# State products of a recurrent cell on GpSimd, tanh in PSUM, and the cell's sweeps over 1024 columns

### What does this kernel compute?

```
def step(S, inp):                     # S: 32 sequences x 4 blocks x 32 x 32
    ...                               # logits, k, v, beta, q of this time step
    uw = mask * softmax(logits); uw = uw / (uw.sum(-1, keepdims=True) + 1e-08)
    kn = k_t / (norm(k_t) + 1e-06)
    retrieved = einsum('bnij,bnj->bni', S, kn)
    delta = v_t - retrieved
    outer = delta[..., :, None] * kn[..., None, :]
    S_upd = tanh(beta_t[..., None] * S + outer)
    S_new = (1.0 - w) * S + w * S_upd          # w = uw[..., None, None]
    Sq = einsum('bnij,bj->bni', S_new, q_t)
    block_out = Sq * (Sq * sigmoid(Sq))
    return S_new, einsum('bn,bnd->bd', sm, block_out)

x = x + attention(layernorm(x))       # causal, 16 heads of 8
x = x + moe_mlp(layernorm(x))         # 8 experts of 256, gelu, top 2
x = x_before + cell(xn) + x
```

### What was edited?

It rewrites the second layer's stage. (1) GpSimd takes the product of the state with beta, the product with the query and three halving additions of that product (32 columns to 4), in each step; VectorE reduces the last 4 columns once for every four steps, and TensorE's identity matmuls are gone. GpSimd also takes parts of the next unit's preparation and of the block's normalizations. (2) The outer product, the addition, and tanh in place lie in PSUM, over 1024 columns in one instruction each; ScalarE forms (1-w) times the old state, over 1024 columns, and the update is one instruction. (3) PSUM for the transformer block shrinks from eight banks to five: score tiles run one after the other through two banks, with one bank for their transposes and one for the values' sums; a ninth column of ones in the values gives the row sums. (4) The next unit is prepared inside the steps of the unit before it, with two sets of buffers.

```diff
-            def scan_step(u, ch, st, beside):
...
-                m = ch.mark(V.tensor_tensor(v3(PRD), v3(St), bi(KN[:, st, :]), ALU.mult))
-                ch.done(V.tensor_tensor(v3(BS), v3(St), bj(BT[:, st, :]), ALU.mult))
...
-                for h in range(2):
-                    V.tensor_tensor(rows(ZB, h), rows(ZB, h), rows(BS, h), ALU.add).then_inc(sig["z_ready"], 1)
-                if st >= 1:
-                    products(u, st - 1)
...
+            def scan_step(ch, u, p, first, last, st):
+                g = u * STEPS + st
+
+                beside(ch, u, p, first, last, st, "A")
+                dve.wait_ge(sig["s_upd"], 2 * g + 2)
+                m = ch.mark(V.tensor_tensor(v3(PRD), v3(St), bi(KNP[:, st, :]), ALU.mult))
+                beside(ch, u, p, first, last, st, "B")
+                ch.reach(m)
+                m = ch.mark(V.tensor_reduce(ZH[0][:, 0:NS], v3(PRD), AX, ALU.add))
+                beside(ch, u, p, first, last, st, "C")
+                ch.reach(m)
+                ch.then(V.tensor_tensor(DEL, RB[p][:, st, NS:2 * NS], ZH[0][:, 0:NS], ALU.subtract))
+                m = ch.mark(V.tensor_tensor(v3(ZP), bj(DEL), bi(KNP[:, st, :]), ALU.mult))
+                beside(ch, u, p, first, last, st, "D")
+                ch.reach(m)
+                dve.wait_ge(sig["bs_ready"], g + 1)
+                V.tensor_tensor(ZP, ZP, BS, ALU.add).then_inc(sig["z_ready"], 2)
+                beside(ch, u, p, first, last, st, "E")
+                dve.wait_ge(sig["u_ready"], g + 1)
+                dve.wait_ge(sig["pq_done"], 1 + g)
+                dve.wait_ge(sig["th_done"], 2 * g + 2)
+                V.scalar_tensor_tensor(St, ZP, SMS[p][:, 4, st:st + 1], US,
+                                       ALU.mult, ALU.add).then_inc(sig["s_upd"], 2)
...
+            def scaled_state(T, p, st):
+
+                pool.wait_ge(sig["s_upd"], 2 * T + 2)
+                G.tensor_tensor(v3(BS), v3(St), bj(BT[p][:, st, :]), ALU.mult).then_inc(sig["bs_ready"], 1)
+
+            def queried(ch, T, g, p, st):
+
+                q = RB[p][:, st, 3 * NS:4 * NS]
+                if not isinstance(T, int) or T > 0:
+                    pool.wait_ge(sig["sq_parts"], T)
+                G.tensor_tensor(v3(PQ), v3(St), bi(q), ALU.mult).then_inc(sig["pq_done"], 1)
+                pool.wait_ge(sig["pq_done"], 1 + T + 1)
+                pq = v3(PQ)
+                ch.then(G.tensor_tensor(pq[:, :, 0:16], pq[:, :, 0:16], pq[:, :, 16:32], ALU.add))
+                ch.then(G.tensor_tensor(pq[:, :, 0:8], pq[:, :, 0:8], pq[:, :, 8:16], ALU.add))
+                if st % 4 == 0:
+                    pool.wait_ge(sig["sq_free"], g + 1)
+                G.tensor_tensor(SQ4[:, st // 4 % 2, st % 4, :, :], pq[:, :, 0:4], pq[:, :, 4:8], ALU.add)\
+                    .then_inc(sig["sq_parts"], 1)
...
+            def kept_state(T, p, st):
+
+                act.wait_ge(sig["s_upd"], 2 * T + 2)
+                nc.scalar.activation(US, St, ACT.Copy, scale=SMS[p][:, 6, st:st + 1]).then_inc(sig["u_ready"], 1)
...
+                    act.wait_ge(sig["z_ready"], 2 * T + 2)
+                    nc.scalar.activation(ZP, ZP, ACT.Tanh).then_inc(sig["th_done"], 2)
+                    after_tanh(u, p, first, last, st)
+                    if st < STEPS - 1:
+                        kept_state(T + 1, p, st + 1)
...
+            def transposes(u, s):
+                pe.wait_ge(sig["f_e"], u * N_SCORE + s + 1)
+                if s >= 1:
+                    pe.wait_ge(sig["f_pc"], u * N_SCORE + s)
                 for k in range(4):
...
+                    last = nc.tensor.transpose(A2[:, k * P:(k + 1) * P], PEX[:, s % 2, k * P:(k + 1) * P], ident)
                 last.then_inc(sig["f_t"], 1)
...
+                if st <= 7 and slot in "BDE":
+                    s = TILE_STEP * st + "BDE".index(slot)
+                    if (st, slot) == (4, "E"):
+                        attention_out(ch, u, 0)
+                    maxima(u, s)
```

More of the change, by code:

```diff
@@ L296, in t3 @@
+        DEL = NSC[:, 0, :]
+        KSQ = TB[:, :].rearrange("p (s j) -> p s j", j=NS)
+        SG = CMP[:, :, :].rearrange("p k n -> p (k n)")
+        A0, A1, A2, A3, A4 = (PB[k] for k in range(5))
+        ZP = PZ[:, :]
+        ZH = (PB[5], PB[6])
+        KNP = PB[7][:, :].rearrange("p (s j) -> p s j", j=NS)
+        TILE_STEP = 3
+        N_SCORE = 24
+        PAIRS = {12: 0, 13: 1, 15: 2, 16: 3, 18: 4, 19: 5, 21: 6, 22: 7}
         def t3(ap):
@@ L310, in bj, with b4, b16, tile_of @@
             return ap.unsqueeze(2).to_broadcast([P, NS, NS])
+        def b4(ap):
+            return ap.unsqueeze(2).to_broadcast([P, STEPS, NB])
+        def b16(ap):
+            return ap.unsqueeze(2).to_broadcast([P, STEPS, NS])
         def tilef(buf, u, i):
             return buf[:, bass.ds(u * TILES + i, 1), :].rearrange("p n d -> p (n d)")
+        def tile_of(s):
+            c, j = s // 3, s % 3
+            return c // 4, c % 4, j
+        def heads_of(s):
+            j = s % 3
+            return tuple(range(4)) if j == 0 else (2 * j - 2, 2 * j - 1)
+        hot = CST[:, C_HOT:C_HOT + NB].unsqueeze(1).to_broadcast([P, STEPS, NB])
+        low4 = CST[:, C_LT4:C_LT4 + NB * NB].unsqueeze(1).to_broadcast([P, STEPS, NB * NB])
+        low8 = CST[:, C_LT8:C_LT8 + E * E].unsqueeze(1).to_broadcast([P, TILES, E * E])
+        cmp4 = tuple(CMP[:, k, :].rearrange("p (n e f) -> p n e f", n=STEPS, e=NB) for k in range(2))
+        cmp8 = tuple(CMP[:, k, :].rearrange("p (n e f) -> p n e f", n=TILES, e=E) for k in range(2))
+        def both_units(eng, unit):
+            unit(0, 0, True, False)
+            with eng.Fori(0, UNITS // 2 - 1) as v:
+                unit(v * 2 + 1, 1, False, False)
+                unit(v * 2 + 2, 0, False, False)
+            unit(UNITS - 1, 1, False, True)
         def cell_sync(sp):
@@ L322, in cell_pool @@
         def cell_pool(pool):
[L323 to L330, removed]
+            G = nc.gpsimd
@@ new lines, in square_keys @@
+            def square_keys(n, p, outputs):
+                pool.wait_ge(sig["p_copied"], (n + 1) * (STEPS // 2))
+                if outputs is not None:
+                    pool.wait_ge(sig["co_ready"], outputs)
+                k = RB[p][:, :, 0:NS]
+                G.tensor_tensor(KSQ, k, k, ALU.mult).then_inc(sig["p_ksq"], 1)
+                beta = RB[p][:, :, 2 * NS:3 * NS]
+                G.tensor_tensor(beta, beta, CST[:, C_BB:C_BB + NS].unsqueeze(1).to_broadcast([P, STEPS, NS]),
+                                ALU.add).then_inc(sig["p_b"], 1)
@@ new lines, in unit @@
+            def unit(u, p, first, last, ch):
+                n, o = u + 1, 1 - p
+                for st in range(STEPS):
+                    T = u * STEPS + st
+                    if st == 0:
+                        pool.wait_ge(sig["p_beta"], u + 1)
+                    scaled_state(T, p, st)
+                    if st > 0:
+                        queried(ch, T - 1, u * 4 + (st - 1) // 4, p, st - 1)
+                    elif not first:
+                        queried(ch, T - 1, u * 4 - 1, o, STEPS - 1)
+                    if st == 1 and not first:
+                        add_ffn(u - 1)
+                    if st == 2 and not first:
+                        block_outputs(ch, u - 1, o)
+                    if st == 9:
+                        normalize(ch, sig["h_var"], u + 1, XN2, u, sig["h_xn"])
+                    if st == 12:
+                        gate_ties(ch, u)
+                    if not last:
+                        if st == 8:
+                            square_keys(n, o, None if first else u)
+                            center_logits(n, o)
+                        if st == 10:
+                            rank_ties(ch, n)
+                            softmax_scale(n, o)
+                        if st == 11:
+                            own_weights(ch, n, o)
+                        if st == 12:
+                            keep_factor(n, o)
+                            normalize(ch, sig["f_var"], n + 1, XNT[:, :, :], n, sig["f_xn"])
+                        if st == 13:
+                            key_norms(ch, n, o)
@@ new lines, in cell_pool @@
+            ch = Chain(pool, pool_chain)
+            square_keys(0, 0, None)
+            center_logits(0, 0)
+            key_norms(ch, 0, 0)
+            rank_ties(ch, 0)
+            softmax_scale(0, 0)
+            own_weights(ch, 0, 0)
+            keep_factor(0, 0)
+            normalize(ch, sig["f_var"], 1, XNT[:, :, :], 0, sig["f_xn"])
+            unit(0, 0, True, False, ch)
+            base = ch.n
+            with pool.Fori(0, UNITS // 2 - 1) as v:
+                ch = Chain(pool, pool_chain, base + v * PER_POOL)
+                unit(v * 2 + 1, 1, False, False, ch)
+                unit(v * 2 + 2, 0, False, False, ch)
+                assert ch.n == PER_POOL, ch.n
@@ L333, in cell_act, with copy_inputs @@
+            ch = Chain(pool, pool_chain, base + (UNITS // 2 - 1) * PER_POOL)
```

(269 more changed lines are left out.)

731 lines of the change are left out of this document (272 added, 459 removed).

### What did one profiled run look like?

One profiled execution on the slowest core, in us unless ns is written; L12 is line 12 of the kernel. 1 busy time (PEld: TensorE's weight loads), 2 busy tenths in 40 slices (PEclk: granted clock), 3 DMA queues, 4 the chain that ended last, 5 costly groups with the idle time before them and its releaser, 6 DMA issues.

```text
span 4724.5 us, 67499 instructions
## 1 busy us (share of the span) xinstructions
PE 3970.4 (84%) x23076; PEld 3095.3 (66%) x23076; DVE 3490.1 (74%) x6414; ACT 2147.9 (45%) x4922; POOL 123.1 (3%) x85
## 2 busy tenths in 40 slices
PE   4337999999989798887979879797988979888797
PEld 1115777777768576766867667586766757676675
DVE  8993222222238988888898898988889898898885
ACT  2222444444445454454545545454444545455452
POOL 0000000000000000000000000000000000000000
PEclk7668999999987887778777786877778777787777
DMA  2000000000000000000000000000000000000001
GB/s 64 0 0 18 0 0 0 0 0 0 0 18 1 1 1 1 1 1 1 1 1 1 1 2 1 1 1 1 1 1 1 1 1 1 1 1 1 1 1 36
DMA packets 13719, 20.08 MB, mean 4 GB/s; under 512 B 920, under 2 KB 10816, under 8 KB 12864
## 3 DMA queue, kind: packets, MB, share of 16 engines
q1 hardware_dynamic: 13376, 15.91, 1.1%
HBM read 11.72 MB, written 4.19 MB: 3 GB/s over the span
## 4 chain that ended last, share of the span: by engine, by line
issue 41%; PE 38%; DVE 18%; ACT 2%; POOL 2%; DVEq 0%; DMA 0%; POOLq 0%; SPq 0%; ACTq 0%
PE PB L557 10%; PE PB L489 6%; PE PB L516 6%; PE PB L500 5%; DVE NSC L783 3%; PE PB L512 3%; PE PB L482 3%; DVE SC L764 2%; DVE SC L803 2%; DVE SC L795 2%; PE PB L485 1%; DVE SC L780 1%; PE PB L576 1%; DVE RX L834 1%; POOL SM L325 1%
## 5 line engine op out<-in xcount | busy, mean ns | idle before, releaser
L557 PE MATMUL PB<-SC,CST 128*128 128x128 f32 x4096 | 750.2, 359 | 78.1 <-DVE SC L764 78.1
L557 PEld LDWEIGHTS PB<-SC,CST 128*128 128x128 f32 x4096 | 709.1, 268 | 135.6 <-issue 74.3
L1332 DVE SCALAR_TENSOR_TENSOR X<-PB,GATE,X 128x128 f32 (+1 forms) x512 | 144.2, 345 | 628.2 <-PE PB L1123 628.2
L1017 ACT ACTIVATE HT<-PB,CST 128x512 f32<-128x512 f32 x512 | 347.1, 689 | 498.9 <-PE PB L1088 497.2
L1123 PEld LDWEIGHTS PB<-W,HT 128*128 128x128 f32 x4096 | 478.9, 194 | 40.6 <-issue 38.3
L355 ACT ACTIVATE W<-PB,NM 128x128 f32<-128x128 f32 (+1 forms) x1024 | 418.0, 422 | 159.7 <-DVE NM L809 159.4
L365 ACT ACTIVATE W<-PB 128x512 f32<-128x512 f32 x384 | 229.9, 603 | 562.3 <-PE PB L516 328.9
L1123 PE MATMUL PB<-W,HT 128*128 128x128 f32 x4096 | 483.6, 278 | 0.0
L1088 PE MATMUL PB<-SC,W 128*128 128x512 f32 x1024 | 461.4, 596 | 0.0
L447 ACT ACTIVATE SC<-SC 128x512 f32<-128x512 f32 x512 | 301.3, 629 | 285.2 <-DVE SC L795 285.2
L576 PE MATMUL PB<-W,HT 128*128 128x128 f32 x2048 | 297.7, 307 | 113.0 <-DVE RX L834 98.5
(11 more groups left out here) (261 smaller groups left out, 5900.9 us busy)
## 6 DMA issues: line engine op xcount, KB each, us to landing
W<-in_W SPq DMA_DIRECT2D x2, 2048.0 KB
out<-X SPq DMA_DIRECT2D x16, 256.0 KB, 2.3
W<-in_W1b SPq DMA_DIRECT2D x1, 1024.0 KB
W<-in_W2b SPq DMA_DIRECT2D x1, 1024.0 KB
X<-in_x SPq DMA_DIRECT2D x1, 512.0 KB, 4.6
WC<-in_WC SPq DMA_DIRECT2D x1, 264.0 KB
WA<-in_WA SPq DMA_DIRECT2D x1, 256.0 KB, 2.6
CST<-in_CST SPq DMA_DIRECT2D x1, 234.5 KB, 2.9
```

What stands on the lines that cost most here:

```text
L557: last = nc.tensor.matmul(PB[7][:, (k % 2) * P:(k % 2 + 1) * P].rearrange("p (i l) -> p i l", l=4), ident, pq[:, :, 4 * m:4 * m + 4], star ...
L1017: nc.scalar.activation(HT[:, e % 2, c * TOK:(c + 1) * TOK], PB[c][:, :], ACT.Relu, bias=CST[:, C_B1 + k:C_B1 + k + 1]).then_inc(sig["b_h"], 1)
```

### What were the times without the change?

| what | before |
|---|---|
| time, median of 3 runs (lowest to highest) | 4705.91 us (4702.62 to 4751.12) |
| the profiled execution: span | 4724.5 us |
| TensorE matmul busy | 3970.4 us, 84% |
| VectorE busy | 3490.1 us, 74% |
| ScalarE busy | 2147.9 us, 45% |
| GpSimd busy | 123.1 us, 3% |
| chain that ended last, by engine | issue 41%, TensorE 38%, VectorE 18% |
| one unit of the cell stage (first VectorE preparation 1404.1 us, sixteenth 4471.0 us) | 204.5 us |

### What happened to the run time?

Slower: a run takes 5.7% more time than it did.

| what | before | after |
|---|---|---|
| time, median | 4714.99 us (4702.62 to 4751.12, 4 runs) | 4990.28 us (4988.36 to 4993.34, 4 runs) |
| ratio after / before, 95% interval | | 1.0567 [1.0526, 1.0609] |
| profiled execution: span, mean granted clock | 4724.5 us, 0.81 | 4986.2 us, 0.67 |
| one unit of the cell stage | 204.5 us | 218.8 us |

The kernel became 5.7% slower (the ratio is estimated over the runs; the two medians alone would give 1.058). The unit of after is the distance of the logits' maxima of every second unit, (4633.4 - 1569.6) / 14 = 218.8 us; 16 units of 14.3 us more are 229 of the 262 us between the two profiled spans. Of the rest, 26.5 us lie ahead of the first step, whose update starts at 1448.17 us in place of 1421.65.

What follows compares the result with a forecast made beforehand. VectorE was taken to bound the cell stage, TensorE its attention steps. Units of 8 x 10.5 + 8 x 9.8 + 3 = 165 us save 16 x 39 = 624 us: about 4080 us; predicted 4100, in 8 of 10 cases 3850 to 4450.

Steps and rivals of the forecast that it cites:

- the identity matmuls, 750 us: Cell stage, TensorE: the matmuls that sum the query products leave TensorE, 750 us in all.
- an attention step of 10.5 us: Eight steps of a unit: 7.9 us chain, three maxima of 0.69 us, one under the tanh, and 1.2 us of waits.
- 1.2 us for waits in the narrower PSUM pipeline: Attention steps: waits beside the chain and the maxima, 1.2 us a step, marked "I think".
- forecast of 165 us: One unit of the cell stage: 8 x 10.5 + 8 x 9.8 + 3 = 165 us, from about 204 us.
- four sweeps of 1.22 us: Left on each step's chain: product, reduction, outer product and addition, 1.22 us each.
- forecast 1.4: The state's update on each step's chain: about 1.4 us.
- forecast 1.1: Tanh over 1024 columns on each step's chain: about 1.1 us, where two halves took 0.63 us each.
- the 3.5 us that VectorE's rows gave: GpSimd's 2944 columns a step would take 3.5 us on VectorE; GpSimd may be over twice as slow before bounding.
- The forecast's strongest way to a slower kernel: GpSimd at four times VectorE's price: 14 us a step, units of about 244 us, 5340 us; slower by over 1%: 0.10.
- The eight steps without attention: Steps with experts, statistics and ranks: 9.8 us each, eight a unit, plus 3 us in the unit's sum.

Runs made afterwards that it cites:

- these two kernels: Changed kernel with unread matmuls after 22 of 24 score tiles a unit, four float32 128x128 or eight bfloat16 128x224: 4813.42 us and 4695.07 us.
- the float32 work: Changed kernel with four unread 128x128 float32 identity matmuls added after the transposes of 22 of 24 score tiles in a unit: 4813.42 us.

### Why was the prediction wrong?

The forecast was 4100 us, a kernel faster by 13%; it took 4990 us and was slower by 5.7%.

**The main cause.** The eight identity matmuls of each step, which the change took from TensorE, had raised TensorE's granted clock in the attention steps. Without them the clock there fell from a mean of 0.73 to 0.51 (0.50 in six of the eight steps), and what else TensorE does in these steps became slower (eight value matmuls take 1.06 us at 1.00 and 1.88 us at 0.50) by more than the removed work: a step went from 12.3 to 16.8 us. Eight identity matmuls a step put back into the changed kernel, with nothing that reads them, brought it from 4990 to 4717 us, the time of the kernel before (ratio 1.0002 [0.9985, 1.0019]), with the clock of the attention steps at 0.77. With seven of each eight left out of the kernel before, and nothing else changed, that kernel took 5006 us: its attention steps ran at 0.50, and five of them that had taken 13.4 us each took 16.2. So in both kernels the attention steps stood at 0.50 to 0.51 without these matmuls, and at 0.77 and 0.73 with them. A record without gaps was not enough by itself: in six attention steps of the changed kernel TensorE was busy in 106 of 106 us, at 0.50.

**The step that failed.** The forecast booked the identity matmuls, 750 us in the rows of before, as load that leaves TensorE, and added up an attention step of 10.5 us along VectorE's chain, with 1.2 us for waits in the narrower PSUM pipeline (fewer banks for scores and transposes), the author's estimate, which no row gave. It had named TensorE as what bounds these steps in the kernel before, yet its sum has no term for the work that stays on TensorE, and it priced no clock, though the cell stage's mean of 0.78 stood in the rows of before. The trace of after shows 134 us for eight attention steps (updates at 2525.91 and 2660.06 us), 16.8 us each, at a mean clock of 0.51. That is 50 us over the forecast, of the 56 us by which this unit of 221.3 us missed its forecast of 165 us (the mean unit of 218.8 us missed it by 54). TensorE's own work at 0.50 is what these steps wait for: with half of the value matmuls of the wide score tiles (two of three tiles) left out, the kernel took 195 us less at a clock of 0.52.

**What was right.** VectorE's chain: four sweeps of 1.22 us, an update of 1.28 us (forecast 1.4) and a tanh of 1.01 us (forecast 1.1), and VectorE's busy time fell by 614 us. GpSimd: its five operations took 1.91 + 2.35 + 1.28 + 0.73 + 0.45 = 6.7 us a step, hidden, as it waited 1372 us for the state before its first product. That is 1.9 times the 3.5 us that VectorE's rows gave for as many columns. The forecast's strongest way to a slower kernel, GpSimd at four times VectorE's price, therefore did not happen: slower came by another way, which it had not seen.

**What was a little off.** The eight steps without attention were forecast at 81 us with the unit's boundary; the unit whose updates were named above shows 87 us, from 2660.06 to 2747.24 us.

**What the rest of the change was worth.** Little, even with the clock back: with eight identity matmuls a step put back, a unit of the changed kernel took 201.2 us against 204.5 before. Its eight attention steps took 113 us, where eight took 99 us before, and the rest of the unit 88 us, where it took 106. What the steps without attention saved was thus mostly lost in the attention steps, and 645 us less of VectorE's busy time did not make a faster kernel. How much of the loss is the added matmuls and how much the fewer PSUM banks was not separated.

**Is a step of 10.5 us possible?** With eight small bfloat16 matmuls added after nearly every tile, four steps in a row at a clock of 1.00 took 11.8, 10.6, 12.1 and 12.0 us, with that added work in them. So at the fast level the forecast's step is about what the changed kernel can do. None of the added work held that level in all units: in the next unit the same instructions ran at 0.50 and took 19.7 to 22.0 us a step, and the kernel as a whole took 4695 us.

### What carries over to other kernels?

Before matmuls are moved off TensorE, read the granted clock of that stretch and ask what else TensorE does there: in these kernels work that looks wasteful was what raised the clock for the rest. Seven of eight identity matmuls left out of the kernel before cost it 291 us, with its attention steps at 0.50, while half of the wide tiles' value matmuls left out of the changed kernel gained 195 us at a clock that was low already (0.52). Price TensorE's remaining work at both levels, from rows at each; here a wide score tile cost 5.18 us at 0.50, and value matmuls that took 1.88 us took 1.06 us at 1.00. A chain that names an engine first is not a bound by itself: GpSimd had 35% of it and 1372 us of waiting.

### What did the runs show of the hardware?

A TensorE whose record has no idle time can stay at the slow level: 106 of 106 us busy at 0.50 in the changed kernel, with score matmuls over 32 rows, value matmuls of nine columns and transposes. With eight float32 identity matmuls of 128x128 put into the changed kernel as one burst a step, seven of a unit's eight bursts began at 0.50, and the clock rose to 1.00 during each of these or about 1 us behind it; six of the spells at 1.00 that followed were measured and lasted from some 3 to some 17 us. The level is not a property of the program alone: with work spread over the tiles, units of one execution ran the same steps at 0.50 (19.7 and 22.0 us) and at 1.00 (10.6 and 11.8 us). The times of these two kernels scatter by 1.8 and 1.5%, where the changed kernel's own four runs lay within 0.1%, and the mean clock goes with them (with the float32 work, 0.791 in the run of 4754.67 us and 0.775 in that of 4838.93 us). The kernel before scatters too: 0.815 in a run of 4691.62 us, 0.804 in one of 4752.86 us. Which property of the added matmuls raises the clock was not separated. In columns, eight bfloat16 matmuls of 128x224 took 1.70 us at 0.50 (from 2658.87 us) and 0.93 us at 1.00 (from 2507.01 us), in the kernel that has them after nearly every tile. Less the last one's own 0.39 and 0.26 us, their starts lie 187 and 96 ns apart, which is 1.2 and 2.3 columns a ns; the 1.2 and 2.4 GHz of the recorded texts stand for these two levels. On GpSimd, two products over the same 1024 columns took 1.91 us (with beta) and 2.35 us (with the query); why they differ stays open.
